# Attention stage of a graph-and-experts tower in units of 512 tokens, four in flight, with its rows as fp16 pairs

## The chip, the cores and the metric

One core of a Trainium2 chip runs the whole kernel in one launch. The metric is the device time of one execution in microseconds (us), median of several runs. The engines named are TensorE (PE, with its weight loads as PEld), VectorE (DVE), ScalarE (ACT), GpSimd (POOL), and the queue of SyncE (SP), which issues DMAs.

## The reference

The input is 128 x 64 frames of 75 nodes with 3 channels. Three graph layers (channels 3, 128, 128, 64) and a mean over the nodes give h, 8192 tokens of 64 channels. Then, in the reference (cut):

```python
h = h + attn(layernorm(h));  h = h + ffn(layernorm(h))
# attn: 128 sequences of 64 tokens
q, k, v = x @ Wq.T, x @ Wk.T, x @ Wv.T
logits = q k^T, zero above the diagonal;  a = relu(logits) / max(row index, 1)
out = (a @ v) @ Wo.T
# ffn: 8 experts, 64 -> 256 -> 64, exact gelu
top_w, top_i = top_k(x @ Wg + bg, 2);  top_w = softmax(top_w)
out = sum over the two chosen experts of top_w * (gelu(x @ W1[e] + b1[e]) @ W2[e] + b2[e])
```

## The kernel before, in words

Everything lives in one function, `build`, with one block of code per engine. The engines meet only at semaphores: `wait_ge` waits, `then_inc` signals. Each engine runs its own instructions in the written order, so an instruction that waits holds all that stand behind it. There are three stages.

- Start and graph layers. SP's queue issues the loads in a written order: the first weights, the 20 parts of x, `xcur` (L369), the list `LATE` of weights for later stages (L376, ten DMAs, among them wq, wk, wv and wg), the expert weights and biases (L378, L381), then seven DMAs of the split adjacency into `ablk` (L386) and four of `w0b` (L389), which the first products read. Then 205 iterations of eight groups of five frames, with PE as the fullest engine. The result is `hbar`, 128 channels by tokens.
- Attention and gates. A tile is 128 tokens (two sequences), a quad is four tiles (512 tokens), a round is two quads, and there are eight rounds. DVE first prepares the later weights (L827 to L857: maxima, powers of two as scales, the fp16 high and low parts of the expert weights, the bias rows), and only then begins the rounds. In a round, everything in fp32: POOL copies `hbar` to `hb` (L452), PE multiplies by w2 (L1140), DVE adds the bias (L882), takes mean and variance of eight tiles (L888, L891, L897), centres (L900), makes the inverse root in four small steps after ACT's square root (L902 to L908), and scales (L936). PE transposes (L1147), ACT copies (L576), PE forms x M (L1151), x N (L1156), the logits (L1161) and the context (L1168), with ACT's copies between (L579, L581) and DVE's relu, mask and row weight in one instruction (L941). DVE adds the residual (L948), POOL keeps it (L458), and a second norm and scaling follow (L888 to L908, L955), a second transpose (L1177), ACT's copies (L587, L588), the low part on DVE (L968) and the gate logits (L1182). For each tile DVE then finds the two best of eight experts with the max and index instructions (`choose`, L916 to L927), one round late.
- Experts. DVE turns the chosen pairs into weights (L988 to L1002), during which PE may already run the first `z_product`s (L1199). Then 16 quads of 16 half experts, with ACT (gelu and high part, L602 and L607), DVE (high and low part, L1011 and L1015) and PE (L1199, L1210, L1217) in step. POOL sums the parts (L477, L484, L486), and SP writes them out.

## Time and profile before

| what | value |
|---|---|
| median of three runs | 2899.66 us (2899.45 to 2900.66) |
| profiled execution, whole time | 2899.95 us |
| its span from first to last instruction | 2898.1 us |
| graph layers end, attention's first DVE instruction | about 2345 us, 2370.59 us |
| last gate logits copied (L916 ends) | 2598.18 us |
| experts' first DVE split (L1011) | 2606.41 us |
| mean granted TensorE clock | 0.952 of full |

The page gives each engine's busy time and its busy share in 40 slices of 72.45 us; the line PEclk is the granted clock in tenths. A timeline row is: start, length, engine, line, operation, output from inputs, count, and in brackets the idle time of that engine before it with what ended it. A row of costs by line gives count, total busy time, mean length in ns and idle time before. A share on the page is an average over the whole span; a stage is read from its own window.

### The profile page before, as it was taken

The numbers are of one execution on the slowest core, as the hardware profiler recorded it, in microseconds if no ns is written. First come the engines' busy times: TensorE is split into PE (matmuls) and PEld (weight loads), VectorE is DVE, ScalarE is ACT, GpSimd is POOL, SyncE is SP. The second block draws the span as 40 slices with busy tenths as digits, with TensorE's granted clock in tenths as the row PEclk, the third lists the DMA queues.
The fourth block names the chain that finished last, engine by engine and source line by source line (L and its number), as shares of the span: only waits on it lengthen the run. The fifth ranks groups of instructions, "written<-read, shape, count | busy, mean of one in ns | idle before, by whom it ended". The sixth has DMA issues, their size and how long they took to land.

```text
span 2898.1 us, 98198 instructions
## 1 busy us (share of the span) xinstructions
PE 2719.8 (94%) x29467; PEld 2221.3 (77%) x29467; DVE 2690.6 (93%) x5357; ACT 2528.4 (87%) x6069; POOL 1931.4 (67%) x2168
## 2 busy tenths in 40 slices
PE   1999999999999999999999999999999968978887
PEld 1888888888888888888888888888888847764444
DVE  7999999999999999999999999999999976559998
ACT  1999999999999999999999999999999932129998
POOL 0878787878888888878787878788888830002332
PEclk9999999999999999999999999999999965559999
DMA  6000000000000000000000000000000000000000
GB/s 140 10 10 10 10 10 10 9 10 10 10 10 10 10 10 10 10 10 10 10 10 10 10 10 9 10 10 10 10 10 10 10 2 0 0 0 6 7 7 10
DMA packets 150247, 34.48 MB, mean 12 GB/s; under 512 B 147833, under 2 KB 148345, under 8 KB 150101
## 3 DMA queue, kind: packets, MB, share of 16 engines
q1 hardware_dynamic: 148933, 33.64, 5.9%
q10 hardware_dynamic: 1296, 0.63, 0.1%
q8 instruction: 8, 0.13, 0.0%
q14 instruction: 10, 0.08, 0.0%
HBM read 9.81 MB, written 2.10 MB: 4 GB/s over the span
## 4 chain that ended last, share of the span: by engine, by line
PE 83%; issue 8%; DVE 4%; POOL 3%; SPq 1%; DMA 1%; ACT 0%; POOLq 0%; DVEq 0%; ACTq 0%
PE bank L1062 39%; PE bank L1078 27%; PE bank L1050 10%; POOL xs L477 2%; PE bank L1044 1%; PE bank L1168 1%; PE bank L1151 1%; PE bank L1156 1%; PE bank L1161 1%; DMA xcur<-xs 1%; DVE xs L888 1%; PE bank L1147 1%; SPq L365 0%; POOL xs L484 0%; POOL xs L486 0%
## 5 line engine op out<-in xcount | busy, mean ns | idle before, releaser
L418 POOL TENSOR_TENSOR ptlo<-pt,pthi 128x375 f16<-128x375 f32 x1640 | 1459.8, 901 | 464.8 <-ACT pthi L516 464.7
L1062 PE MATMUL bank<-ablk,h0hi 125*128 125x150 f16 (+1 forms) x9840 | 1292.5, 239 | 0.9 <-DVE h0lo L754 0.9
L1062 PE MATMUL bank<-ablk,h0lo 125*128 125x150 f16 (+1 forms) x4920 | 1127.6, 239 | 0.0
L754 DVE SCALAR_TENSOR_TENSOR h0lo<-bank,h0hi 125x384 f16<-125x384 f32 x1640 | 906.0, 553 | 63.3 <-ACT h0hi L511 7.7
L516 ACT ACTIVATE pt<-bank 128x375 f32<-128x375 f32 x1640 | 802.8, 490 | 74.0 <-PE bank L1062 3.4
L1062 PEld LDWEIGHTS bank<-ablk,h0hi 125*128 125x128 f16 x9840 | 839.0, 97 | 3.3 <-DVE h0lo L754 1.2
L511 ACT ACTIVATE h0hi<-bank 125x384 f16<-125x384 f32 x1640 | 829.3, 506 | 11.2 <-PE bank L1050 11.1
L516 ACT ACTIVATE pthi<-bank 128x375 f16<-128x375 f32 x1640 | 800.3, 488 | 0.0
L766 DVE SCALAR_TENSOR_TENSOR q<-bank,col,abar 128x375 f32<-128x375 f32 x1230 | 738.6, 600 | 1.1 <-PE bank L1078 0.9
L1050 PEld LDWEIGHTS bank<-w0b,yt 72*128 72x128 f16 x4920 | 400.1, 99 | 225.9 <-DMA yt<-ylo 67.3
L777 DVE TENSOR_REDUCE hbar<-q 128x750 f32 (+1 forms) x615 | 568.2, 924 | 0.2
L1050 PE MATMUL bank<-w0b,yt 72*128 72x128 f16 x4920 | 547.8, 219 | 7.0 <-DMA w0b<-w0x 6.8
L1078 PE MATMUL bank<-pthi,w1shi 128*128 128x375 f16 x1640 | 531.4, 324 | 1.4 <-POOL ptlo L418 1.3
L1078 PE MATMUL bank<-ptlo,w1shi 128*128 128x375 f16 x1640 | 528.8, 322 | 0.0
L1078 PE MATMUL bank<-pthi,w1slo 128*128 128x375 f16 x1640 | 527.4, 322 | 0.0
L1062 PEld LDWEIGHTS bank<-ablk,h0lo 125*128 125x128 f16 x4920 | 472.3, 96 | 3.3
L428 POOL TENSOR_TENSOR qaway<-h1away,abar 128x375 f32<-128x375 f32 x410 | 404.2, 986 | 0.0
L524 ACT ACTIVATE h1away<-bank,col 128x375 f32<-128x375 f32 x410 | 240.9, 588 | 0.0
L1078 PEld LDWEIGHTS bank<-ptlo,w1shi 128*128 128x128 f16 x1640 | 158.5, 97 | 104.2 <-issue 0.2
L777 DVE TENSOR_REDUCE hbar<-qaway 128x375 f32 (+1 forms) x410 | 218.9, 534 | 0.0
L1217 PEld LDWEIGHTS bank<-xs 128*128 128x128 f16 x3072 | 116.7, 99 | 122.3 <-DVE xs L1015 105.3
L477 POOL TENSOR_TENSOR xs<-xs 128x512 f32<-128x512 f32 x48 | 60.7, 1265 | 217.5 <-DVE xs L1025 217.5
(204 smaller groups left out, 2230.5 us busy)
## 6 DMA issues: line engine op xcount, KB each, us to landing
yt<-yhi SPq DMA_DIRECT2D x816, 8.8 KB
yt<-ylo SPq DMA_DIRECT2D x816, 8.8 KB
xs<-in_x SPq DMA_DIRECT2D x20, 360.4 KB, 18.2
xcur<-xs SPq DMA_DIRECT2D x205, 35.2 KB, 2.2
out<-xs SPq DMA_DIRECT2D x16, 128.0 KB, 2.0
ew<-in_ew SPq DMA_DIRECT2D x3, 512.0 KB
bn1row<-in_bn1t ACTq DMA_DIRECT2D x1, 320.0 KB, 5.2
bn2row<-in_bn2t ACTq DMA_DIRECT2D x1, 160.0 KB, 7.5
```

The costliest lines, as they stand in the source:

```text
L418: pool.tensor_tensor(ptlo[:, s % PBUF, :], pt[:, s % PBUF, :], pthi[:, s % PBUF, :], ALU.subtract)\
L428: pool.tensor_tensor(qaway[:, k, :], h1away[:, :], abar[:, :, :].rearrange("p f u -> p (f u)"), ALU.mult).then_inc(away_q, 1)
L477: pool.tensor_tensor(part(0), part(0), part(k), ALU.add).then_inc(d_pool, 1)
L511: act.activation(h0hi[:, s % HBUF, :], bank[s % 2][0:BLOCK, 0:BLOCKS * C], ACT.Relu).then_inc(hi_done, 1)
L516: act.activation(dst[:, s % PBUF, :], bank[2 + s % 2][:, 0:GROUP], ACT.Copy, scale=PSCALE)\
L524: act.activation(h1away[:, :], bank[4 + s % 2][:, 0:GROUP], ACT.Relu, bias=cols["beta1"])\
L754: v.scalar_tensor_tensor(h0lo[:, s % HBUF, :], bank[s % 2][0:BLOCK, 0:BLOCKS * C], 0.0, h0hi[:, s % HBUF, :], ALU.max, ALU.subtract).then_ ...
L766: v.scalar_tensor_tensor(q[:, NEAR.index(s), :], bank[4 + s % 2][:, 0:GROUP], c["nbeta1"], abar[:, :, :].rearrange("p f u -> p (f u)"), AL ...
L777: v.tensor_reduce(frames, src[:, k:k + n, :].rearrange("p g (f u) -> p (g f) u", u=V), X, ALU.add)\
L1050: mm = pe.matmul(bank[s % 2][:, b * C:(b + 1) * C], yt[:, n:n + P], w0b[:, r * C:(r + 1) * C], start=True, stop=True, skip_group_check=True)
L1062: mm = pe.matmul(bank[2 + s % 2][:, c0:c0 + width], h[:, s % HBUF, b * C:(b + 1) * C], a[0:BLOCK, ABASE[b]:ABASE[b] + width], start=first, ...
L1078: mm = pe.matmul(bank[4 + s % 2][:, 0:GROUP], w[:, :], p[:, s % PBUF, :], start=(w is w1shi and p is pthi), stop=(p is ptlo))
```

## The change

What it does, part by part:

- The attention stage works on units of one quad. A phase of the new loop handles up to five units at different ages: the youngest (`first`), then `second`, `third`, `last`, and `after` for the gate logits. There are 20 phases for 16 units. Each engine has its own written order inside a phase. PSUM banks 2k and 2k+1 belong to unit k of four.
- The normalized rows are split into a high and a low fp16 part side by side (ACT high, POOL low), so that one fp16 transpose of 128 columns turns both, and the products with M, N and the gate matrix run in fp16, twice, with high and low weights. The products with w2 (`h_product`) and of attention with values (`context`) stay fp32.
- The mask is a large negative value, added in PSUM by one bf16 product ahead of the logits; relu is on ACT. The row weight moves behind the context product (`share`).
- Centring and scaling of both norms move from DVE to POOL. POOL's copy of the residual goes.
- The gate logits of all tiles are kept, and the two best experts are found in one batch of wide instructions after the last phase, where the max and index instructions per tile stood in each round. The first `z_product` waits for the first step of it, ACT's first gelu for its 14th.
- In the preparation ACT makes the high fp16 parts of the expert weights and DVE the low parts straight from the fp32 weights; scales and parts for M, N and the gate matrix are added. `s_ready` comes later in it.
- On SP's queue `LATE` loses four DMAs, and nine are added behind the wait for `s_asplit`, ahead of `ablk`.

The diff, cut to its core:

```diff
...
-        LATE = [(causal, "causal"), (iota8, "iota8"), (w2, "w2"), (wq, "wq"), (wk, "wk"), (wv, "wv"), (wot, "wot"),
-                (wg, "wg"), (eb1, "eb1"), (ew2, "ew2")]
+        LATE = [(causal, "causal"), (iota8, "iota8"), (w2, "w2"), (wot, "wot"), (eb1, "eb1"), (ew2, "ew2")]
...
+            for k in range(2):
+                for t, name in ((wq, "wq"), (wk, "wk"), (wv, "wv")):
+                    sp.dma_start(t[:, k * D:(k + 1) * D], dram[name]).then_inc(s_late, 16)
+                sp.dma_start(wg[k * D:(k + 1) * D, :], dram["wg"][0:D, :]).then_inc(s_late, 16)
+            sp.dma_start(bg[:, :, :], dram["wg"][D:D + 1, :].partition_broadcast(P)).then_inc(s_late, 16)
...
+            def phase(quad):
+                ahead = quad(-1)
+                if ahead:
+                    hb_copy(*ahead)
+                first, last = quad(0), quad(3)
+                if last:
+                    n, k = last
+                    done(pool, f_ag, n, QUAD)
+                    free(pool, f_hi, n, 2)
+                    free(pool, f_lo, n, 2)
+                    center(n, k, x2, h2_of(n), norms[1]).then_inc(f_xc, 1)
+                if first:
+                    n, k = first
+                    done(pool, e_ag, n, QUAD)
+                    free(pool, e_hi, n, 2)
+                    free(pool, e_lo, n, 2)
+                    center(n, k, xn, hs[k], norms[0]).then_inc(e_xc, 1)
+                if last:
+                    n, k = last
+                    done(pool, f_rs, n)
+                    done(pool, f_xc, n)
+                    scale(x2, norms[1], k).then_inc(f_xn, 1)
+                if first:
+                    n, k = first
+                    done(pool, e_rs, n)
+                    done(pool, e_xc, n)
+                    scale(xn, norms[0], k).then_inc(e_xn, 1)
+                if last:
+                    n, k = last
+                    done(pool, f_hi, n)
+                    split = halves(x2hl[k % 2])
+                    pool.tensor_tensor(split[:, :, 1, :], by_tile(x2[k % 2]), split[:, :, 0, :], ALU.subtract)\
+                        .then_inc(f_lo, 1)
+                if first:
+                    n, k = first
+                    done(pool, e_hi, n)
+                    split = halves(xhl[k % 2])
+                    pool.tensor_tensor(split[:, :, 1, :], by_tile(xn[k % 2]), split[:, :, 0, :], ALU.subtract)\
+                        .then_inc(e_lo, 1)
+
+            def hb_copy(n, k):
+                free(pool, e_h, n, 2)
+                pool.tensor_copy(hb[k % 2], hbar[:, bass.ds(n * QTOK, QTOK)]).then_inc(e_hb, 1)
...
+            act.activation(w1hi, ew1[:, :], ACT.Copy, scale=cols["s1"]).then_inc(s_whi, 1)
+            act.activation(w2hi, ew2[:, :], ACT.Copy, scale=cols["s2"]).then_inc(s_whi, 1)
+            def phase(quad):
+                first, second, third, last = [quad(g) for g in range(4)]
+                if last:
+                    n, k = last
+                    done(act, f_ve, n)
+                    act.activation(norms[1][k]["rs"], norms[1][k]["ve"], ACT.Sqrt).then_inc(f_rt, 1)
+                if second:
+                    n, k = second
+                    done(act, e_t, n)
+                    free(act, e_v, n, 2)
+                    act.activation(xt[k % 2], xbank(k)[:, 0:QTOK // 2].bitcast(F16), ACT.Copy).then_inc(e_xt, 1)
+                if third:
+                    n, k = third
+                    done(act, e_l, n)
+                    free(act, e_c, n, 2)
+                    act.activation(attn[k % 2], xbank(k)[:, :], ACT.Relu).then_inc(e_at, 1)
+                    done(act, e_v, n)
+                    act.activation(vo[k % 2], ybank(k)[:, QUAD * D:2 * QUAD * D], ACT.Copy).then_inc(e_vo, 1)
+                if first:
+                    n, k = first
+                    done(act, e_ve, n)
+                    act.activation(norms[0][k]["rs"], norms[0][k]["ve"], ACT.Sqrt).then_inc(e_rt, 1)
+                if second:
+                    n, k = second
+                    done(act, e_s, n)
+                    act.activation(shi[k % 2], xbank(k)[:, :], ACT.Copy, scale=STOP).then_inc(e_shi, 1)
+                if last:
+                    n, k = last
+                    done(act, f_xn, n)
+                    free(act, f_t, n, 2)
+                    act.activation(halves(x2hl[k % 2])[:, :, 0, :], by_tile(x2[k % 2]), ACT.Copy).then_inc(f_hi, 1)
+                if first:
+                    n, k = first
+                    done(act, e_xn, n)
+                    free(act, e_t, n, 2)
+                    act.activation(halves(xhl[k % 2])[:, :, 0, :], by_tile(xn[k % 2]), ACT.Copy).then_inc(e_hi, 1)
+                if last:
+                    n, k = last
+                    done(act, f_t, n)
+                    act.activation(xn2t[:, bass.ds(n * QTOK, QTOK)], xbank(k)[:, 0:QTOK // 2].bitcast(F16), ACT.Copy)\
+                       .then_inc(f_x2t, 1)
+
...
+            for k, p, scale in ((0, "p1", "s1"), (1, "p2", "s2"), (3, "pm", "km"), (4, "pn", "kn"), (5, "pgw", "kg")):
                 power_of_two(c[p], wtop[:, k:k + 1])
                 link(v.reciprocal(c[scale], c[p]))
                 link(v.tensor_scalar(c[scale], c[scale], HTOP, None, ALU.mult))
+            for src, hi, lo, scale in ((mp, mhi, mlo, "km"), (np_, nhi, nlo, "kn"), (wg[:, :], ghw, glw, "kg")):
+                link(v.tensor_scalar(hi[:, :], src, c[scale], None, ALU.mult))
+                link(v.scalar_tensor_tensor(lo[:, :], src, c[scale], hi[:, :], ALU.mult, ALU.subtract))
...
+            def stats(n, k, src, norm, bs, ag, ve):
+                for t in range(QUAD):
+                    v.bn_stats(norm[k]["bn"][:, 6 * t:6 * t + 6], src[:, ch4(t)]).then_inc(bs, 1)
+                alone(v, bs, (RING + n + 1) * QUAD)
+                for t in range(QUAD):
+                    v.bn_aggr(norm[k]["mv"][:, 2 * t:2 * t + 2], norm[k]["bn"][:, 6 * t:6 * t + 6]).then_inc(ag, 1)
+                done(v, ag, n, QUAD)
+                var = norm[k]["mv"].rearrange("p (t s) -> p t s", s=2)[:, :, 1]
...
+            def phase(quad):
+                first, second, third, last, after = [quad(g) for g in range(5)]
+                if after:
+                    n, k = after
+                    done(v, f_g, n)
+                    v.tensor_tensor(gl[:, bass.ds(n * QUAD * E, QUAD * E)].rearrange("p (t e) -> p t e", e=E),
+                                    xbank(k)[:, QUAD * D:QUAD * D + QUAD * E].rearrange("p (t e) -> p t e", e=E),
+                                    bg[:, :, :].broadcast_to([P, QUAD, E]), ALU.add).then_inc(f_gl, 1)
+                if first:
+                    n, k = first
+                    done(v, e_h, n)
+                    free(v, e_xc, n, RING)
+                    v.tensor_tensor(by_tile(hs[k]), by_tile(ybank(k)[:, 0:QUAD * D]),
+                                    bias2[:, :].unsqueeze(1).broadcast_to([P, QUAD, D]), ALU.add).then_inc(e_hs, 1)
+                chains = []
+                if last:
+                    n, k = last
+                    chains.append(root_steps(n, k, norms[1], f_rt, f_nw, f_rs))
+                    for step in chains[0]:
+                        step()
+                if first:
+                    n, k = first
+                    alone(v, e_hs, RING + n + 1)
+                    stats(n, k, hs[k], norms[0], e_bs, e_ag, e_ve)
+                if second:
+                    n, k = second
+                    done(v, e_shi, n)
+                    v.scalar_tensor_tensor(slo[k % 2], xbank(k)[:, :], STOP, shi[k % 2], ALU.mult, ALU.subtract)\
+                     .then_inc(e_slo, 1)
+                if first:
+                    n, k = first
+                    for step in root_steps(n, k, norms[0], e_rt, e_nw, e_rs):
+                        step()
+                if third:
+                    n, k = third
+                    done(v, e_c, n)
+                    v.scalar_tensor_tensor(h2_of(n), ybank(k)[:, 0:QUAD * D], share[:, :], hs[k], ALU.mult, ALU.add)\
+                     .then_inc(e_h2, 1)
+                    alone(v, e_h2, RING + n + 1)
+                    stats(n, k, h2_of(n), norms[1], f_bs, f_ag, f_ve)
+
...
+            def pick_top(scores, value, hits):
+                step(v.tensor_tensor(same3, scores, wide(value), ALU.is_equal))
+                step(v.tensor_tensor(same3, same3, places, ALU.mult))
+                step(v.tensor_reduce(spot, same3, X, ALU.min))
+                step(v.tensor_tensor(hits, places, wide(spot), ALU.is_equal))
+
+            done(v, f_gl, QUADS - 1)
+            step(v.tensor_reduce(top1, gl3, X, ALU.max))
+            pick_top(gl3, top1, wd3)
+            step(v.scalar_tensor_tensor(gl2, wd, -3.0e38, gl, ALU.mult, ALU.add))
+            step(v.tensor_reduce(top2, gl23, X, ALU.max))
+            v.tensor_tensor(gap, top2, top1, ALU.subtract).then_inc(c_gap, 1)
+            pick_top(gl23, top2, hit3)
...
+            def logits(n, k):
+                done(pe, e_slo, n)
+                pe.matmul(xbank(k)[:, :].rearrange("p (t l) -> p t l", t=QUAD), ident_b[:, :],
+                          barred[:, :].unsqueeze(1).broadcast_to([P, QUAD, TILE]), start=True, stop=False,
+                          skip_group_check=True)
+                for t in range(QUAD):
+                    for part in (shi, slo):
+                        mm = pe.matmul(xbank(k)[:, tok4(t)], xt[k % 2][:, tok4(t)], part[k % 2][:, tok4(t)],
+                                       start=False, stop=(part is slo), skip_group_check=True)
+                    if t == QUAD - 1:
+                        mm.then_inc(e_l, 1)
+                    for w in (nhi, nlo):
+                        mm = pe.matmul(ybank(k)[:, QUAD * D + t * D:QUAD * D + (t + 1) * D], xt[k % 2][:, tok4(t)],
+                                       w[:, :], start=(w is nhi), stop=(w is nlo), skip_group_check=True)
+                mm.then_inc(e_v, 1)
...
+            def phase(quad):
+                first, second, third, last, after = [quad(g) for g in range(5)]
+                if after:
+                    gates(*after)
+                if first:
+                    h_product(*first)
+                if second:
+                    n, k = second
+                    done(pe, e_lo, n)
+                    free(pe, f_gl, n, RING)
+                    turn_over(n, k, xhl, e_t)
+                if third:
+                    logits(*third)
+                if second:
+                    s_product(*second)
+                if third:
+                    context(*third)
+                if last:
+                    n, k = last
+                    done(pe, f_lo, n)
+                    turn_over(n, k, x2hl, f_t)
+
...
-            pe.wait_ge(b_x2l, QUADS)
-            pe.wait_ge(b_top, 2 * ROUNDS)
+            pe.wait_ge(f_x2t, RING + QUADS)
+            pe.wait_ge(c_dve, 1)
```

## Rows read from the trace of the kernel before

**Rows 1.** The page: engines' busy time, and granted clock in 40 slices.

```profile
PE 2719.8 (94%) x29467; PEld 2221.3 (77%) x29467; DVE 2690.6 (93%) x5357; ACT 2528.4 (87%) x6069; POOL 1931.4 (67%) x2168
...
PEclk9999999999999999999999999999999965559999
```

**Rows 2.** Windows: stretch, length, busy per engine, then granted clock, DMA share, GB/s.

```profile
2376.00:2388.00 12.00, 12.00 (x43) 8.39 (x41) 0.69 (x1) 3.02 (x6) 0.00 (x0) 0.50 0.00 0
...
2612.00:2614.00 2.00, 2.00 (x23) 1.18 (x21) 1.26 (x3) 1.86 (x4) 0.00 (x0) 0.69 0.02 4
```

**Rows 3.** Timeline of SP's queue and of PE at the start.

```profile
43.02 0.56 SPq L376 DMA_DIRECT2D causal<-in_causal  x1
...
51.78 6.17 SPq L386 DMA_DIRECT2D ablk<-asplit  x7
...
62.51 0.80 PE L1050 MATMUL bank<-w0b,yt 72*128 72x128 f16 x6 [6.76 <-DMA w0b<-w0x]
```

**Rows 4.** Timeline of the preparation ahead of the attention stage.

```profile
2354.59 1.41 DVE L835 TENSOR_SCALAR ew<-ew,col 128x2048 f32<-128x2048 f32 x1
...
2357.29 2.58 DVE L837 TENSOR_TENSOR xs<-ew,xs 128x2048 f16<-128x2048 f32 x1
2358.32 2.02 POOL L452 COPY xs<-hbar 128x512 f32 x1 [0.59 <-PE bank L1140]
...
2370.59 0.76 DVE L882 TENSOR_TENSOR xs<-bank,bias 128x256 f32<-128x256 f32 x2 [0.15 <-DVE xs L857]
```

**Rows 5.** Timeline of one attention round of two quads.

```profile
2459.58 1.89 PE L1147 MATMUL bank<-ident,xs 128*64 128x128 f32 x8 [1.23 <-DVE xs L936]
...
2467.01 0.38 ACT L581 ACTIVATE xs<-bank 128x256 f32<-128x256 f32 x1 [3.01 <-PE bank L1156]
...
2474.13 0.42 DVE L948 TENSOR_TENSOR xs<-xs,bank 128x256 f32<-128x256 f32 x1 [1.21 <-PE bank L1168]
2474.74 0.40 POOL L458 COPY xs<-xs 128x256 f32 x1 [22.82 <-DVE xs L948]
...
2475.59 3.62 PE L1140 MATMUL bank<-w2s,xs 128*128 128x64 f32 x16
...
2476.29 1.11 DVE L888 BATCH_NORM_STATS2 xs<-xs 128x6 f32<-128x64 f32 x8
...
2477.56 0.64 DVE L891 BATCH_NORM_AGGREGATE xs<-xs 128x2 f32<-128x6 f32 x8 [0.16 <-DVE xs L888]
...
2486.27 0.20 DVE L902 RECIPROCAL xs<-xs 128x8 f32<-128x8 f32 x1
...
2487.11 0.76 DVE L936 TENSOR_TENSOR xs<-xs 128x256 f32<-128x256 f32 x2
```

**Rows 6.** Costs by line and form, attention rounds: count, busy us, mean ns, idle.

```profile
L587 ACT ACTIVATE xs<-bank 64x512 f32<-64x512 f32 x16 | 9.4, 588 | 27.6 <-PE bank L1177 27.6
L452 POOL COPY xs<-hbar 128x512 f32 x12 | 7.4, 619 | 11.6 <-PE bank L1140 11.6
...
L968 DVE SCALAR_TENSOR_TENSOR xs<-bank,xs 64x512 f16<-64x512 f32 x4 | 2.7, 693 | 2.1 <-ACT xs L588 2.0
```

**Rows 7.** The same view, experts' stage: POOL's elementwise work.

```profile
L484 POOL TENSOR_TENSOR xs<-xs 128x256 f32<-128x256 f32 x16 | 11.6, 724 | 2.6 <-POOL xs L477 2.5
```

**Rows 8.** Timeline from the last gate logits to the experts' first products.

```profile
2597.99 0.19 DVE L916 COPY xs<-bank 128x32 f32<-128x32 f32 x1 [1.27 <-PE bank L1182]
...
2600.75 4.42 PE L1199 MATMUL bank<-xs 128*128 128x512 f16 x10 [2.80 <-DVE xs L927]
...
2602.26 0.69 DVE L998 TENSOR_TENSOR xs<-iota,xs 128x512 f32<-128x512 f32 x1
...
2606.41 0.75 DVE L1011 TENSOR_SCALAR xs<-bank,col 128x512 f16<-128x512 f32 x1
...
2608.48 0.85 PE L1217 MATMUL bank<-xs 128*128 128x64 f16 x12
```

More of the change, by code:

```diff
@@ L470, in part @@
+            done(pool, e_h2, QUADS - 1)
             def part(k):
@@ L592, in _ @@
+            phases(act, phase)
             act.wait_ge(c_gap, 1)
-            act.activation(egap, gap, ACT.Exp).then_inc(c_exp, 1)
-            act.wait_ge(c_dve, 3)
+            act.activation(egap, gap, ACT.Exp, scale=cols["kgi"]).then_inc(c_exp, 1)
+            act.wait_ge(c_dve, 14)
             act.activation(egap, den, ACT.Gelu)
@@ L857, in _ @@
             link(v.memset(pick[0:3, :], 1.0))
+            link(v.tensor_scalar(iotam, iota8[:, :], -float(E), None, ALU.add))
             v.sem_inc(s_b2, 1)
[L861 to L873 removed]
@@ L980, in _ @@
+            phases(v, phase)
             n = [0]
@@ L1186, in _, with h_product, turn_over @@
-            h_product(0)
-            with pe.Fori(0, ROUNDS - 1) as j:
-                body(j)
-            body(ROUNDS - 1, last=True)
+            def h_product(n, k):
+                done(pe, e_hb, n)
+                free(pe, e_h2, n, RING)
+                for t in range(QUAD):
+                    mm = pe.matmul(ybank(k)[:, ch4(t)], hb[k % 2][:, tok4(t)], w2s[:, :], start=True, stop=True,
+                                   skip_group_check=True)
+                mm.then_inc(e_h, 1)
+            def turn_over(n, k, src, out_sem):
+                dst = xbank(k)[:, 0:QTOK // 2].bitcast(F16)
+                for t in range(QUAD):
+                    mm = pe.transpose(dst[:, tok4(t)], src[k % 2][:, tok4(t)], ident16[:, :])
+                mm.then_inc(out_sem, 1)
```

473 lines of the change are left out of this document (198 added, 275 removed).

## The prediction, made before the changed kernel was run

> **What bounds the kernel now.** I read the page first: PE, DVE and ACT are all near nine tenths busy, and the granted clock is full but for slices 33 to 36 [rows 1]. Those slices are the attention stage, so the share of the whole span says little, and the stage was read alone. In a window inside a round PE is busy for all of 12.00 us at a clock of 0.50, which is 1.2 GHz, while DVE works 0.69 us and ACT 3.02 us [rows 2]. So for most of a round PE works alone, on fp32 products at half clock: eight products of 64 columns take 3.62 us, and eight transposes 1.89 us [rows 5]. In the rest of the round DVE's norm chain runs while PE stands. The stage goes from DVE's first bias addition at 2370.59 [rows 4] to the copy of the last gate logits at 2597.99 + 0.19 [rows 8], which is 227.6 us, or 14.2 us for each of the 16 quads. The graph layers and the experts are not edited, so the change is worth what happens in these 227.6 us, plus three edges of it: the start, the preparation and the choice of experts.
>
> **The new phase.** Work is in PE's order, at half clock, since half clock is what every row of the stage shows. Columns of fp16 cost what ten products of 512 cost, 4.42 / 10 less the tail, 0.427 each [rows 8]: 0.107 for 128 columns, 0.053 for 64. The 12 products of 64 columns that take 0.85 with their tail are at most 0.071 each [rows 8], so 64 columns or fewer are bounded by 0.053 and 0.071.
> - PE: gates, 8 products of 8 columns, at 0.06: 0.48. h_product, four fp32 products, half of 3.62: 1.81 [rows 5]. Four fp16 transposes: 0.43. Logits with mask: 0.43 + 8 x 0.107 + 8 x 0.053 = 1.71. s_product, two of 512: 0.85. Sum 5.28, at which s is there. Then context, 1.81, and the second transposes, 0.43. Total 7.5, against 14.2 now.
> - DVE: bias 0.42, as one addition of 256 columns [rows 5]. A root chain is 0.84, from the start of the reciprocal at 2486.27 to the scaling at 2487.11 [rows 5]. Statistics of four tiles are half of 1.11, a wait of 0.16, half of 0.64 and a step of 0.2: 1.24 [rows 5]. The low part of s is 0.69 [rows 6]. Two roots, two statistics, two additions of 0.42, the low part and the gate addition of 0.2: 5.9.
> - ACT: four copies of 512 columns at 0.59 [rows 6], three of 256 at 0.38 [rows 5], two roots of 0.2 (as small as DVE's reciprocal of 0.20 [rows 5]): 3.9.
> - POOL: six elementwise works of 256 columns at 0.72 [rows 7] and one copy at 0.62 [rows 6]: 4.9.
>
> No engine is full at 11, so the engines do not set the phase; the written orders do. The loop is this. PE may start the gates only when ACT's last copy of the phase before is done; h_product follows at 0.48 and ends at 2.29. A hand-over costs 0.19 from DVE to POOL (2474.55 to 2474.74 [rows 5]); from PE to ACT or DVE I take 0.25, an estimate, slightly above it. DVE adds the bias from 2.54 to 2.96, makes the root of `last` to 3.80 and the statistics of `first` to 5.04. ACT has meanwhile copied xt (2.97 to 3.56), waited for the logits (4.3), done relu to 5.17, vo to 5.55, the root of `first` to 5.8, and only then takes the high part of s, to 6.38, though s was there at 5.28. DVE's low part ends at 7.15, its root of `first` at 7.99. POOL scales `first`, 0.19 + 0.72, to 8.90, and only behind it makes the low part of `last`, 0.08 + 0.72, to 9.70. PE turns it, to 10.2, and ACT copies it, 0.25 + 0.59, to 11.07. That releases the next gates: 11.1 us per phase. The low part of `first` and DVE's second statistics (to 9.7) lie beside it.
>
> **Fill and drain.** There are 20 phases. The first four hold three gaps in which one unit goes alone through root, POOL's scaling, ACT, POOL, PE, ACT, PE, ACT, DVE. Laid out with the same prices, unit 1's root ends at 9.9, unit 2's at 17.6, unit 3's at 25.3, and the fourth phase at 28.3. Twelve full phases follow, 12 x 11.1 = 133.2. The last four have no new unit; their ends come at 6.9, 13.1, 18.5 and, with gates and addition, 19.5. Together 28.3 + 133.2 + 19.5 = 181.0 against 227.6: a gain of 46.6. The fill and drain may be off by 4 us either way.
>
> **The choice of experts.** Now it is 8.42 us from the last gate logits to DVE's first split (2597.99 to 2606.41 [rows 8]), the last round's choose included; in the other rounds choose lies beside PE's products, so taking it away there buys nothing in that cover. The new batch has 15 wide steps of 512 elements. One such step is 0.69 [rows 8], with 0.03 for the wait on itself 0.72, in sum 10.8. Three small steps at 0.2 and a reciprocal of 64 columns, which lies between 0.2 and 0.69 and is taken at 0.5, add 1.1, and the addition of the last logits 0.2: 12.1. DVE comes to its first split 3.7 us later, with nothing to hide it, since PE, ACT and DVE all start the experts from it. Bounds 2 and 6. The first products wait one step only, and then have over 10 us for work that takes 4.42 [rows 8].
>
> **The preparation.** The scaling and the cast of the expert weights leave DVE: 2354.59 to 2357.29 for 2048 columns [rows 4], half as much for 1024, 4.05 in all, besides a memset and two small copies, say 0.8. ACT's two passes stand beside the new scales. Added are 30 small steps, less the copies 28, at 0.2: 5.6. Net +0.7; bounds -1 and +3. The low parts keep their length (2.58 [rows 4]). PE waits for s_ready, but DVE has the bias rows to make behind it, as long as the first h_product needs.
>
> **The start.** This edit looks free and is not. SP's queue issues 15 DMAs from 43.02 to 51.78, 0.584 each, then without a gap the seven of `ablk` and the four of `w0b` [rows 3]. PE's first products of the graph layers, at 62.51, end an idle time of 6.76 us put down to w0b's DMA [rows 3]. The change puts nine issues there and takes four away. Five times 0.584 is +2.9 us on the path of everything behind; bounds 1.5 and 4.4 (5 x 6.17 / 7 [rows 3]).
>
> **Sum.** 46.6 - 3.7 - 0.7 - 2.9 = 39.3. The profiled execution took 2899.95 us, its span 2898.1, and the 1.85 around it stays. 2899.95 - 39.3 = 2860.7; it stands 0.3 above the median, so 2860.
>
> [...] PE was busy in 12.00 of 12.00 us at 0.50, and again in 2.00 of 2.00 us where the clock rose from half to full inside the experts' start, 0.69 on average [rows 2]. So a busy engine alone did not raise the clock. [...] On POOL: a copy that takes 0.619 on average [rows 6] took 2.02 while DVE ran an operation with two inputs in SBUF [rows 4]. The Trainium skill, page "SBUF — State Buffer", section "Who interferes with whom", limits this to DVE work with two SBUF inputs or in a two-port mode; by it the long DVE works of the new phase, which read PSUM or one input, block nothing, and the third rival's time would not come about.
>
> **The rivals.**
> 1. The clock rises to 2.4 GHz in the attention phases. For it: fp16 with 512 columns replaces weight-bound fp32. Against: PE works 7.5 of 11.1 us, less than now, with stops behind the context, and now it stays at half in every slice. All PE terms halve: gates 0.24, h_product to 1.14, statistics to 3.9, ACT's high part to 4.7, low part 5.5, root 6.3, POOL 7.2 and 8.0, transposes 8.3, copy 9.1. So 12 x 9.1 + 42 = 151 for the stage, 30 us less: 2831.
> 2. Hand-overs are longer. About ten lie in the loop. At 0.2 more each, a phase has 13.1, 24 us more: 2884. For it: every instruction now waits on a semaphore of another engine; against: the 0.19 of rows 5.
> 3. POOL is blocked by DVE, and the kernel is slower. If each of its seven works loses the 1.40 that separates 2.02 from 0.62 [rows 4, 6], it has 6 x 2.12 + 2.02 + 7 x 0.08 = 15.3 us per phase and becomes the bound. That is 12 x 4.2 = 50 more: 2911. It decides from 39.3 / 12 + 11.1 = 14.4 us per phase on. Against it: DVE's operations with two SBUF inputs are of four columns here, and the 2.58 us operation that blocked the copy is gone from the loop.
> 4. The change does not overlap: POOL's or ACT's order holds each unit until the one before has passed, and a phase costs what a quad costs now, 14.2. Then nothing moves, about 2897.
>
> **Chances.** Forecast 0.60, rival 1 0.18, rival 2 0.15, rival 3 0.05, rival 4 0.02. A measurement of this kernel tells 0.2% from no change, 5.8 us. Faster 0.93, same 0.02, slower 0.05. The forecast's own range from the edges' bounds and a phase of 10.6 to 11.8 is 2850 to 2872. The range from 2828 to 2884 holds it, rival 1 for the greater part and half of rival 2: about 0.83.
>
> **What would show it.** Right: starts of h_product 11.1 us apart at clock 0.50; POOL's scaling ended by DVE's root; the gates waiting for ACT; w0b's products near 65.4; 12.1 us from the last gate addition to L1011's successor. Wrong: a clock of 1.00 in the stage; POOL's works over 1 us each; phases over 13 us; PE waiting for DVE where I have ACT's order; or a start that stays at 62.5.

## The result and the profile after

| | before | after |
|---|---|---|
| median of four runs each | 2900.16 us (2899.45 to 2901.53) | 2851.49 us (2850.78 to 2852.22) |
| ratio, with 95% interval | | 0.983 (0.982 to 0.984) |
| profiled execution, its span | 2899.95, 2898.1 | 2850.78, 2849.0 |
| mean granted TensorE clock | 0.952 | 0.967 |

The kernel is 48.7 us faster. It was forecast at 2860, with 2828 to 2884 as the range. The span fell by 49.1 us, and the two traces split this at four marks: DVE's `w2s` (the end of the graph layers), its first bias addition, its last gate addition and its first split in the experts.

| stretch | before | after | change | forecast |
|---|---|---|---|---|
| start and graph layers | 2345.09 | 2350.00 | +4.9 | +2.9 |
| preparation | 25.5 | 27.3 | +1.8 | +0.7 |
| attention | 227.6 | 167.9 | -59.7 | -46.6 |
| choice of experts | 8.4 | 12.1 | +3.7 | +3.7 |
| experts | 291.7 | 291.8 | 0 | 0 |

The page of the kernel after, to lay beside [rows 1]:

```profile
PE 2643.2 (93%) x29483; PEld 2152.9 (76%) x29483; DVE 2661.4 (93%) x5181; ACT 2545.1 (89%) x6119; POOL 1978.1 (69%) x2248
...
PEclk9999999999999999999999999999999995569999
```

The shares look as before. Only the slices below full clock are one fewer, because the stage is shorter. Windows of the kernel after (columns as in [rows 2]), two of 40 us and three short ones inside one phase:

```profile
2400.00:2440.00 40.00, 30.58 (x201) 24.51 (x200) 21.37 (x120) 12.93 (x33) 15.59 (x27) 0.50 0.00 1
2440.00:2480.00 40.00, 29.05 (x194) 23.16 (x193) 20.68 (x113) 14.18 (x36) 16.64 (x28) 0.63 0.00 0
...
2470.00:2473.00 3.00, 2.91 (x20) 2.03 (x17) 1.63 (x10) 1.91 (x5) 1.19 (x2) 0.58 0.00 0
2473.00:2476.00 3.00, 0.55 (x6) 0.24 (x5) 2.14 (x14) 0.91 (x2) 2.33 (x4) 0.99 0.00 0
2476.00:2479.00 3.00, 2.69 (x20) 2.64 (x21) 0.32 (x2) 0.20 (x2) 0.66 (x2) 0.50 0.00 0
```

No engine is full: PE, the fullest, works 30.58 of 40 us. The start, on the timeline, answers to [rows 3]:

```profile
43.22 0.56 SPq L431 DMA_DIRECT2D causal<-in_causal  x1
...
47.63 0.59 SPq L437 DMA_DIRECT2D wq<-in_wq  x1
...
53.53 2.05 SPq L441 DMA_DIRECT2D eb<-in_eb  x3
55.62 6.16 SPq L446 DMA_DIRECT2D ablk<-asplit  x7
...
66.33 0.80 PE L1164 MATMUL bank<-w0b,yt 72*128 72x128 f16 x6 [11.05 <-DMA w0b<-w0x]
```

PE's first product is 3.8 us later than before (62.51), ended by the same wait for the DMA of w0b, as forecast. One phase, from gates to gates, on the timeline (it answers to [rows 5]):

```profile
2435.09 0.19 PE L1294 MATMUL bank<-ghw,xs 128*128 128x8 f16 x1 [0.91 <-ACT xs L714]
...
2435.68 1.94 PE L1251 MATMUL bank<-w2s,xs 128*128 128x64 f32 x8
2437.66 0.42 DVE L1049 TENSOR_TENSOR xs<-bank,bias 128x256 f32<-128x256 f32 x1 [1.64 <-PE bank L1251]
...
2439.68 0.60 ACT L690 ACTIVATE xs<-bank 128x512 f32<-128x512 f32 x1 [1.00 <-PE bank L1273]
2440.18 0.38 ACT L692 ACTIVATE xs<-bank 128x256 f32<-128x256 f32 x1
...
2440.64 0.60 ACT L700 ACTIVATE xs<-bank 128x512 f16<-128x512 f32 x1
...
2440.70 1.94 PE L1286 MATMUL bank<-xs 128*128 128x64 f32 x8
...
2441.27 0.69 DVE L1064 SCALAR_TENSOR_TENSOR xs<-bank,xs 128x512 f16<-128x512 f32 x1 [1.22 <-ACT xs L700]
2441.88 0.17 DVE L1021 RECIPROCAL xs<-xs 128x4 f32<-128x4 f32 x1
...
2442.71 0.61 POOL L514 TENSOR_TENSOR xs<-xs 128x256 f32<-128x256 f32 x1 [1.60 <-DVE xs L1033]
2443.28 0.67 POOL L548 TENSOR_TENSOR xs<-xs 128x256 f16<-128x256 f32 x1
2444.01 0.61 PE L1258 MATMUL bank<-ident,xs 128*128 128x128 f16 x4 [1.37 <-POOL xs L548]
2444.76 0.60 ACT L714 ACTIVATE xs<-bank 128x512 f16 x1 [0.98 <-PE bank L1258]
2445.52 0.19 PE L1294 MATMUL bank<-ghw,xs 128*128 128x8 f16 x1 [0.90 <-ACT xs L714]
```

Follow the brackets from the bottom up. The gates wait for ACT's copy, ACT for PE's transposes, those for POOL's low part. That stands behind POOL's scaling, which waits for DVE's root. The root stands behind DVE's low part of s, and that waits for ACT's high part (L700). ACT comes to it behind relu, vo and a root, and relu waited for the logits, which stand behind h_product and the gates. It is the forecast's loop in the forecast's order: 10.43 us here, against 11.1. One link is tighter than forecast: ACT was to reach the high part 0.5 us after s was there, but here s_product ends at 2440.60 and ACT's root at 2440.65, so PE and ACT are late together. The last gate logits and the end of the batch, which answer to [rows 8]:

```profile
2545.07 0.19 DVE L1042 TENSOR_TENSOR xs<-bank,bg 128x32 f32<-128x32 f32 x1 [3.65 <-PE bank L1294]
2545.30 0.69 DVE L1103 TENSOR_REDUCE xs<-xs 128x64 f32<-128x512 f32 x1
2546.02 0.69 DVE L1097 TENSOR_TENSOR xs<-xs 128x512 f32<-128x512 f32 x1
...
2557.17 0.75 DVE L1125 TENSOR_SCALAR xs<-bank,col 128x512 f16<-128x512 f32 x1
```

A wide step every 0.72 us, and 12.10 us from addition to split.

### The profile page after: what moved, and what is told of

Read it like the earlier page. It is cut to its first block, busy times and chain, and to the rows that moved or that the text cites. A ratio compares the mean times of both kernels' runs of the same rounds, so it can differ in the third digit from the quotient of the medians.

```text
span 2849.0 us, 98352 instructions
## 1 busy us (share of the span) xinstructions
PE 2643.2 (93%) x29483; PEld 2152.9 (76%) x29483; DVE 2661.4 (93%) x5181; ACT 2545.1 (89%) x6119; POOL 1978.1 (69%) x2248
## 4 chain that ended last, share of the span: by engine, by line
PE 82%; issue 8%; POOL 4%; DVE 2%; ACT 1%; SPq 1%; DMA 1%; POOLq 0%; ACTq 0%; DVEq 0%
PE bank L1176 40%; PE bank L1192 28%; PE bank L1164 11%; POOL xs L580 2%; PE bank L1158 1%; DMA xcur<-xs 1%; PE bank L1251 1%; PE bank L1258 1%; PE bank L1273 0%; POOL xs L587 0%; SPq L420 0%; POOL xs L589 0%; POOL xs L514 0%; POOL xs L548 0%; ACT xs L714 0%
## 6 DMA issues: line engine op xcount, KB each, us to landing
xs<-in_x SPq DMA_DIRECT2D x20, 360.4 KB, 18.3
```

## The experiments

Theory A is the forecast's own: the start pays for SP's queue, and the stage is a loop of hand-overs through four engines, in which DVE's order (the low part of s ahead of the root of `first`) and half-clock fp32 on the loop cost time, while fp32 beside the loop, and the clock there, cost little. The rivals are named in the expectations. All times are medians. A ratio is to the kernel before on the same chip, its interval is about 0.0015 to each side, and 0.983 is the kernel after.

**1. The start.** The nine DMAs behind those of w0b.

```diff
-            for k in range(2):
-                for t, name in ((wq, "wq"), (wk, "wk"), (wv, "wv")):
-                    sp.dma_start(t[:, k * D:(k + 1) * D], dram[name]).then_inc(s_late, 16)
...
                 sp.dma_start(w0b[r:YUSED:STACK, r * C:(r + 1) * C], w0x[:, :]).then_inc(s_w0b, 16)
+            for k in range(2):
+                for t, name in ((wq, "wq"), (wk, "wk"), (wv, "wv")):
+                    sp.dma_start(t[:, k * D:(k + 1) * D], dram[name]).then_inc(s_late, 16)
...
```

> The changed kernel with its nine added DMAs (wq, wk, wv, wg twice, bg) issued behind w0b's instead of ahead of ablk. Theory A, SP's queue is on the path at the start: PE's first graph-layer product moves from 66.33 us to about 60.3 (nine issues at 0.60 to 0.74 less), and the whole kernel from 2851.5 to about 2845.5, 6 us faster, somewhat less if w0x, which SP then waits for, is late (it is written near 56 us). Rival B, PE waits there for something else (DVE's preparation or x): the first product stays near 66 and the time at 2851. The same nine DMAs then stand ahead of the first y loads; if these matter, half of the gain is lost again.

2847.07 us (2845.92 to 2848.08), ratio 0.9813 (0.9796 to 0.9829): 4.4 less than the kernel after. Its timeline:

```profile
45.05 0.56 SPq L431 DMA_DIRECT2D causal<-in_causal  x1
...
51.54 6.16 SPq L441 DMA_DIRECT2D ablk<-asplit  x7
57.75 3.27 SPq L444 DMA_DIRECT2D w0b<-w0x  x4
61.06 0.55 SPq L448 DMA_DIRECT2D wq<-in_wq  x1
...
62.27 0.80 PE L1165 MATMUL bank<-w0b,yt 72*128 72x128 f16 x6 [6.57 <-DMA w0b<-w0x]
```

PE begins 4.06 us earlier, at 62.27 where 60.3 was expected, and the kernel gains 4.4 where 6 were expected; the two ratios' intervals overlap, so it is the trace that decides. SP's queue came to these loads 1.83 us later than in the kernel after (45.05 against 43.22), because PE's product ahead of them had waited longer for the DMA of `xcur` (to 43.45 against 41.63). Counted from there, PE's first product comes 17.22 us later and not 23.11: 5.89 less, which is what nine issues take. So the price of the start is real. The nine transfers cost nothing visible where they stand now: the graph layers behind them last 2283.1 us, against 2283.7.

**2. DVE's root first.** The four root steps of `first` ahead of the low part of s; the same work.

```diff
+                if first:
+                    n, k = first
+                    for step in root_steps(n, k, norms[0], e_rt, e_nw, e_rs):
+                        step()
                 if second:
                     n, k = second
                     done(v, e_shi, n)
...
```

> The changed kernel with two pieces of DVE's order in a phase exchanged: the four root steps of the youngest unit ahead of the low part of s. No work is added or removed. Theory A, the loop is the chain of written orders: the root starts when ACT's root is ready, some 1.15 us earlier in each phase, POOL, PE and ACT behind it follow, and the phase falls from 10.4 to about 9.3 us: 12 x 1.15 + about 1 in fill and drain, 2851.5 to about 2837. Rival B, an engine's load or its clock sets the phase (PE 7.5 us of work at half clock with its fixed stops): no work changes, so the phase stays at 10.4 and the time at 2851.

2834.86 us (2833.48 to 2836.83), ratio 0.977 (0.9754 to 0.9786). POOL's copies of `hbar` mark the phases. The first and the eleventh in a row of the loop:

```profile
2399.56 0.61 POOL L559 COPY xs<-hbar 128x512 f32 x1
...
2492.32 0.61 POOL L559 COPY xs<-hbar 128x512 f32<-128x512 f32 x1
```

That is 92.76 / 10 = 9.28 us per phase; the same count in the kernel after gives (2506.25 - 2402.75) / 10 = 10.35. An order of two items on one engine was worth 1.07 us in each phase, 16.6 us in all. So the loop does run through the root.

**3. fp32 on the loop.** The product with w2 in bf16.

```diff
-        hb = two(QTOK)
+        hb = [a.bitcast(BF16) for a in two(QTOK // 2)]
...
-... hb[k % 2][:, tok4(t)], w2s[:, :], start=True
+... hb[k % 2][:, tok4(t)], w2b[:, :], start=True
```

> The changed kernel with the product by w2 in the attention stage in bf16 (hb and a bf16 copy of w2s), so that PE's 1.8 us of it become about 0.25; its precision is lost. Theory A, this product lies in the loop, ahead of the bias addition and of the logits: the phase falls by about 1.5, from 10.4 to 8.9, the time to about 2832. Rival B, PE's load sets the phase: the same gain here and in the next kernel. Rival C, the clock: if fp32 products had held it low, the clock of the stage rises towards 1.00 and the gain is over 24 us.

2832.38 us (2831.29 to 2834.16), ratio 0.9762 (0.9746 to 0.9778): 19.1 less, with phases of (2490.63 - 2402.36) / 10 = 8.83 us. The clock did not rise towards 1.00, as rival C had it: 0.60, 0.63 and 0.59 in the three stretches of 40 us from 2400, against 0.50, 0.63 and 0.67 in the kernel after.

**4. fp32 beside the loop.** The context product in bf16.

```diff
-        attn = two(QTOK)
+        attn = [a.bitcast(BF16) for a in two(QTOK // 2)]
...
-        vo = two(QUAD * D)
+        vo = [a.bitcast(BF16) for a in two(QUAD * D // 2)]
```

> The changed kernel with the context product (relu output times values) in bf16, so that PE's other 1.8 us of fp32 become about 0.25; its precision is lost. Theory A: it lies beside DVE's and POOL's part of the loop, so the phase stays at 10.4 and only the drain gains 1 to 3 us: 2849. Rival B, PE's load sets the phase: 1.5 us per phase, 2832, as with the product by w2. Rival C, the clock: rises towards 1.00 as fp32 leaves the middle of the phase, and the time falls by 10 us or more.

2849.93 us (2848.46 to 2850.52), ratio 0.9822 (0.9806 to 0.9838): 1.6 less, at the edge of what can be told. PE then waits 2.94 us for POOL's low part instead of 1.37:

```profile
2444.06 0.40 PE L1258 MATMUL bank<-ident,xs 128*128 128x128 f16 x4 [2.94 <-POOL xs L548]
```

The clock of the same three stretches is 0.54, 0.67 and 0.67, so rival C did not come here either. Runs 3 and 4 make the same kind of product cheaper by the same means, and only the one on the loop pays. PE's time as such is not the bound.

**5. The clock.** Six fp16 products of 256 columns ahead of the context; they are extra and feed nothing.

```diff
                 done(pe, e_vo, n)
+                for _ in range(FILLER):
+                    pe.matmul(ybank(k)[:, QUAD * D:2 * QUAD * D], ident16[:, :], xt[k % 2][:, 0:QUAD * D], start=True,
+                              stop=True, skip_group_check=True)
...
```

> The changed kernel with six further fp16 products of 256 columns per phase on PE, ahead of the context product, into a half bank that nobody reads any more: work for nothing, 1.3 us at half clock, in a place where PE stood idle. It tells what a higher granted clock would be worth and whether dense work brings it. Theory A, the chain: the work lies beside the loop (context then ends near 8.7 us of the phase, the second transposes start at 8.9), so the time stays at 2851 to 2853 if the clock stays. Rival B, a busier PE is granted the full clock through most of the phase: mean clock of the stage from 0.6 to over 0.8, PE's terms ahead of the low part of s halve, the phase falls to about 9 and the time to about 2835.

2850.02 us (2849.63 to 2850.89), ratio 0.9824: 1.5 less. First a window of its trace, then, on its timeline, h_product and the context product, to be laid beside the 1.94 of L1251 and of L1286 above:

```profile
2400.00:2440.00 40.00, 28.33 (x222) 22.63 (x220) 21.43 (x120) 13.73 (x34) 16.39 (x29) 0.71 0.01 1
```

```profile
2435.58 1.94 PE L1252 MATMUL bank<-w2s,xs 128*128 128x64 f32 x8
...
2441.25 1.00 PE L1290 MATMUL bank<-xs 128*128 128x64 f32 x8
...
2443.91 0.61 PE L1259 MATMUL bank<-ident,xs 128*128 128x128 f16 x4 [1.65 <-POOL xs L549]
```

The granted clock of the stretch rises from 0.50 to 0.71 (in the next two stretches of 40 us it is 0.71 and 0.67, against 0.63 and 0.67), the context takes 1.00 us instead of 1.94, and PE then waits for POOL as before. Work thrown in cost nothing, and a faster clock at this place gave nearly nothing: phases of (2505.43 - 2403.65) / 10 = 10.18 us. But in most phases h_product kept its 1.94, so PE's terms on the loop still ran at half clock, and full clock through most of the phase, as rival B had it, did not come. Two phases show what it is worth on the loop. There h_product took 1.18 and 1.08 us (at 2425.91 and 2476.96), and POOL's copies around it stand 9.58 and 9.36 us apart (2424.42 to 2434.00, 2475.57 to 2484.93) instead of 10.2 to 10.4.

**6. The batch alone**, in the kernel before: `choose` reduced to a copy of the logits, and the wide steps at the end.

```diff
-                v.wait_ge(b_gate, 2 * j + k + 1)
...
+                    v.tensor_copy(gl[:, bass.ds((2 * j + k) * QUAD * E, QUAD * E)], bank[4 * k + 3][:, 0:QUAD * E])\
+                     .then_inc(b_gl, 1)
...
+            def pick_top(scores, value, hits):
+                step(v.tensor_tensor(same3, scores, wide(value), ALU.is_equal))
...
```

> The kernel before with one part of the change alone: the two best experts picked in one batch of wide steps after the last round, the max and index instructions per tile gone from the rounds. Theory A: in the rounds the choice lay beside PE's products and its removal gives nothing, at the end the batch takes 12.1 us where 8.4 stood, so 3.7 us slower than before: 2903.5 beside 2899.7. Rival B, the choice was on the path of each round (about 3 us of DVE in eight rounds): 15 to 20 us faster, and then part of the gain of the whole change is the batch's.

2904.38 us (2902.26 to 2908.71), ratio 1.0017 (1.0007 to 1.0027), or +4.05 over the kernel before beside it. Its last gate copy and first split:

```profile
2598.26 0.19 DVE L917 COPY xs<-bank 128x32 f32<-128x32 f32 x1 [1.27 <-PE bank L1184]
...
2610.36 0.75 DVE L1013 TENSOR_SCALAR xs<-bank,col 128x512 f16<-128x512 f32 x1
```

12.10 us again. From the first bias addition to the last gate copy the stage takes 227.5 us (2370.79 to 2598.26), against 227.4 before, so the rounds that the batch empties give nothing back, and this part of the change is a loss by itself.

**7. All orders laid anew**, the same instructions: POOL, ACT and DVE serve `last` ahead of `first` in each phase, PE turns `last` ahead of the context.

```diff
-                if third:
-                    context(*third)
                 if last:
                     n, k = last
                     done(pe, f_lo, n)
                     turn_over(n, k, x2hl, f_t)
+                if third:
+                    context(*third)
...
```

> The changed kernel with all four written orders of a phase laid out anew, same work: POOL finishes the older unit (centre, scale, low part) before it touches the youngest, ACT takes that unit's high part first and its last copy ahead of the youngest's high part, DVE makes its root ahead of the bias addition and the youngest's root ahead of the low part of s, PE turns it ahead of the context product. Theory A, the orders set the phase: the chain through POOL and back goes, and what is late next is PE's own work of 7.5 us at half clock, so the phase falls from 10.4 to about 7.8, with fill and drain some 33 us: 2818. Rival B, the clock also rises because PE no longer stands: 7.0 per phase, 2808. Rival C, DVE's chain (statistics of the older unit to its root) is late next: 8.6 per phase, 2829.

2823.7 us (2820.04 to 2824.34), ratio 0.9735 (0.9718 to 0.9751): 27.8 less, with phases of (2478.19 - 2398.44) / 10 = 7.98 us; 2818 and 7.8 were expected. The chain of this run, a stretch of 8.3 us in order of time (start, length, what):

```profile
2412.03 1.88 PE bank L1278 x8
2414.09 0.50 DVE xs L1065
...
2415.50 0.39 DVE xs L1003 x4
2416.11 0.21 ACT xs L672
2416.35 0.19 DVE xs L1013
2417.20 0.62 POOL xs L514
...
2418.17 0.59 ACT xs L682
2418.80 0.61 PE bank L1255
...
2420.33 1.96 PE bank L1278 x8
```

What comes last now is another loop: context, residual, second norm and POOL's scaling of the older unit, then ACT's copy of xt for a younger one, which stands behind ACT's high part of the older, then s and the next context. So the claim on the orders held, but what is late next is PE's own work only in part. PE is busy 34.49 of the 40 us from 2400; that little is left to gain by order alone is argued from this and was not tried.

**8. Orders, start, and the preparation moved.** Run 7 with edit 1, and DVE's low parts of the expert weights and the bias rows taken out of the preparation and put behind `first`'s root in the first three phases.

```diff
+                    if isinstance(n, int) and n < 3:
+                        spare[n]()
...
```

> The new orders together with the nine DMAs behind w0b's (4.4 us in the run of its own) and with DVE's late preparation (bias rows, low parts of the expert weights, 9 us) moved into the first three phases, where DVE waits for the one unit in flight. Theory A: the gains add, 2818 - 4.4 - about 7 = 2806. Rival B: the moved preparation delays the fill phases as much as it saved, and only the 4.4 come off.

2816.03 us (2814.51 to 2819.0), ratio 0.9706 (0.969 to 0.9722); 2806 was expected, which is 2812 once run 7's measured time stands for its forecast. The trace says why. The preparation is 9.0 us shorter (27.3 to 18.3), but the attention stage takes 146.7 us instead of run 7's 138.1. From the first bias addition to the first phase of the loop it takes 29.2 us instead of 21.7. So most of what was taken out came back in the fill, where one unit goes alone and DVE is on its path.

**9 and 10. The same work in the drain, and not moved.** In run 7 DVE stands 2.95, 4.30 and 3.65 us in the last four phases, each time waiting for another engine. Run 9 puts the moved work there; run 10 is run 7 with the start edit only.

```diff
+                    if isinstance(second[0], int) and second[0] == QUADS - 1:
+                        spare[0]()
...
+                    if isinstance(n, int) and n == QUADS - 1:
+                        bias_rows()
+                        split_low(ew2[:, :], w2hi, w2lo, "s2")
                     done(v, e_c, n)
...
```

> Where DVE's work on the expert weights and bias rows can be hidden. In the run with it in the fill phases the preparation got 9.0 us shorter (27.34 to 18.31) and fill and drain 8.6 longer. In the same orders without that move DVE stands three times in the drain: 2.95 us ahead of the last unit's low part, 4.30 ahead of its addition behind the context, 3.65 ahead of the last gate logits. Here the low part of the first expert weights (1.85) goes into the first, the bias rows and the low part of the second weights (2.8 + 1.85) into the second, the rest (2.3) into the third. Theory A (idle time ahead of a wait for another engine costs nothing to fill, while the fill phases are DVE's own chain): the stage grows by 0.3 only, so 9.0 - 0.3 less than these orders with the start edit: 2823.7 - 4.4 - 8.7 = 2811, bounds 2808 and 2814. Rival D (DVE's work slows POOL's or ACT's on the last unit's path as much): no gain over the fill version, 2816.

> The laid-anew orders with only the nine DMAs moved behind w0b's. Theory A (the start's cost adds to all else, since graph layers and attention follow each other): 2823.7 - 4.4 = 2819.3. Rival E (part of it is lost, since the run with all edits came 3.7 above the sum of its parts and that loss lies in the start): 2821 to 2823.

Run 9: 2812.19 us (2810.66 to 2812.85), ratio 0.9699 (0.9682 to 0.9715). Run 10: 2819.0 us (2816.12 to 2819.79), ratio 0.9725 (0.9708 to 0.9741), as theory A had it. The median of run 9 also fits theory A, but its trace does not: the stage is 143.4 us, 5.1 more than run 10's 138.3, where 0.3 was expected. By POOL's copies of `hbar`, 2.0 of this lies in ten phases of the loop (81.2 against 79.1 us), where the two kernels run the same code; the five traces of runs 7 to 11 lie anywhere from 79.1 to 81.2 there, so this is put down to spread. The fill is 0.8 shorter and the drain 3.8 longer. The timeline of run 9 shows the greater part of these 3.8:

```profile
2485.40 2.34 DVE L986 SCALAR_TENSOR_TENSOR xs<-ew,col,xs 128x2048 f16<-128x2048 f32 x1
2485.56 2.65 POOL L515 TENSOR_TENSOR xs<-xs 128x256 f32<-128x256 f32 x1 [0.63 <-DVE xs L1033]
...
2490.99 0.69 DVE L1072 SCALAR_TENSOR_TENSOR xs<-bank,xs 128x512 f16<-128x512 f32 x1 [3.24 <-ACT xs L698]
```

POOL's scaling took 2.65 us instead of 0.61, and ended 0.47 us after DVE's long operation with two inputs in SBUF. This is the mechanism of the prediction's third rival, met outside the loop. DVE itself was idle for 3.24 us behind it.

**11. Not beside POOL.** In run 9, that DVE operation waits until POOL is done.

```diff
+                        done(v, f_lo, last[0])
                         spare[0]()
```

> Only the first of the moved pieces changes its place: DVE's low part of the first expert weights (2048 columns, two inputs in SBUF, 2.34 us) waits until POOL has made the low part of the unit before, where in the drain version it began together with POOL's scaling, which took 2.65 us instead of 0.61. Theory F (DVE's operation held POOL, and POOL the last unit): POOL's scaling is 0.61 again, DVE's operation about 1.85, DVE's low part of s follows it some 1.7 us earlier than in the drain version, 2812.2 - 1.7 = 2810.5. Theory G (the scaling was long for another reason, or the delay is hidden behind other work): scaling still over 1 us, or time unchanged at 2812 or above, since the new wait only delays DVE.

2811.51 us (2810.86 to 2812.78), ratio 0.9696 (0.9683 to 0.9709). The timeline:

```profile
2485.98 0.61 POOL L515 TENSOR_TENSOR xs<-xs 128x256 f32<-128x256 f32 x1 [0.63 <-DVE xs L1033]
...
2487.82 2.35 DVE L986 SCALAR_TENSOR_TENSOR xs<-ew,col,xs 128x2048 f16<-128x2048 f32 x1 [1.92 <-POOL xs L534]
2490.21 0.69 DVE L1073 SCALAR_TENSOR_TENSOR xs<-bank,xs 128x512 f16<-128x512 f32 x1
```

POOL's work is 0.61 again, so theory F holds for its cause: the same DVE operation, moved behind POOL's work, no longer stretches it. A wait that idles DVE for 1.92 us made what follows earlier: counted from the low part of s one phase before, the next one comes 1.2 us earlier than in run 9, where 1.7 was expected. From that mark (2480.72 in run 9, 2481.15 here) to the last gate addition (2507.03, 2505.41) run 9 takes 26.31 us and this one 24.26. DVE's operation lasts 2.35 either way; it was expected at 1.85 alone. In the medians the gain is 0.7, which a spread of 2 us cannot tell. The whole stage took 140.2 us, still 1.9 more than run 10's. This version has the lowest median, 40 us under the kernel after.

## Why the prediction came out right, point by point

- **The account.** By its terms the forecast was 10 us too cautious, in three places: attention 13.1 better, start 2.0 and preparation 1.1 worse. -39.3 - 13.1 + 3.1 = -49.3, against the span's -49.1. That the last two went the other way brought the sum 3.1 us nearer to the result, which is luck.
- **The phase.** 11.1 was foreseen, 10.3 is the mean from 2403.6 to 2527.4 (123.8 / 12), so 9.4 of the 13.1 are here, and the phase lies below the forecast's own bounds of 10.6 to 11.8. The loop is right in order and in members, as runs 2, 3 and 4 show, and the terms were a little large. ACT's works of 0.60 follow each other at 0.50 and not at 0.59 (2439.68 to 2440.18 above). DVE's four steps of a root take 0.72, not 0.84; they have four columns, and those that were priced had eight. POOL's works take 0.61 and 0.67, not 0.72, and follow at 0.57. In sum ACT's high part of s ends 0.23 us earlier than laid out (6.15 from the phase's start), though PE has s at 5.51 and not at 5.28. From there DVE's low part and root take 0.22 less (to 7.54), POOL's hand-over, scaling and low part 0.4 less (to 8.86, 1.32 and not 1.71). ACT's copy to the next gates takes 0.16 that I had left out.
- **Fill and drain.** 28.3 and 19.5 were foreseen; 26.3 (the first addition to the gates of the fifth phase) and 17.9 came out. They are made of the same terms.
- **The choice of experts.** +3.7, exact in both kernels that have it (run 6). That the emptied rounds give nothing back was right as well.
- **The start.** The mechanism is right (run 1), its size was short. The step at fault is the price of 0.584, a mean over fifteen different issues: the nine that were added take (53.53 - 47.63) / 9 = 0.66 each, the four that went took 0.57 each, and the seven of `ablk` begin 3.84 us later than before (51.78 to 55.62), PE 3.82. Of this 0.2 is not the edit's. The load of `causal`, the first of the list, was issued anywhere from 42.47 to 45.59 us in the thirteen traces. From there to PE's first product it takes 19.49 us in the two kernels with the old order, 22.95 to 23.12 in the six with the new one, and 17.22 to 18.18 in the five with the nine DMAs behind. So the edit costs 3.5 to 3.6, and run 1 took back more than that, the whole price of nine issues, since it did not put the other four back. The graph layers end another 1.1 us later. They are edited nowhere and last 2281.7 to 2284.8 us in the thirteen traces, so 1.1 is within their spread.
- **The preparation.** +1.8 where 0.7 stood, inside its bounds. DVE runs through it almost without a stop in both kernels, so it can be taken apart. What went is 6.2 us and not 4.85, since the memset and the two small copies took 1.8 from start to start and not 0.8. The 30 added steps take about 7.6 us, 0.25 each and not 0.2, since those of 64 to 128 columns are 0.22 to 0.35 long. The rest is a wait of 0.50 for PE ahead of the sum for `bias`.
- **Rival 1, the clock.** It came in part. In the first phases of the loop the clock stays at 0.50. From about 2451 on the granted clock is 0.99 to 1.00 for some 3 us of each phase, though in the very stretch in which PE works 0.55 of 3.00 us, and it is 0.50 again when the next fp32 products come. PE had worked 2.91 of 3.00 us just before that rise, but 2.94 and 2.83 of 3.00 us from 2404 to 2410 brought none, and no run settles what brings it. Rival 1 halved all PE terms. In fact it was chiefly the context that shrank, from 1.94 to 1.50 in later phases, off the loop, while h_product stayed at 1.94, and the phase went from 10.43 to 10.26. Run 5 shows that a higher clock beside the loop is worth under 2 us. On the loop it is worth more, some 0.8 us in each of the two phases of run 5 that had it there, but no run has it throughout.
- **Rival 2** (longer hand-overs) and **rival 4** (no overlap) did not come: the hand-overs in the rows above take 0.04 to 0.16 us (PE's product with w2 to DVE 0.04, DVE to POOL 0.08, PE to ACT 0.14), against the 0.19 and 0.25 that were priced, and four units do overlap, at 10.3 us per phase and not 14.2.
- **Rival 3.** Not in the loop, where POOL's works are 0.61 and 0.67 each. The reason given for that (no long DVE operation with two inputs in SBUF) is borne out by runs 9 and 11, where one such operation stretched a POOL work by 2.04 us. The Trainium skill, page "SBUF — State Buffer", section "Who interferes with whom", says that such an instruction contends with a GpSimd one that reads SBUF; the traces agree, at 2.65 against 0.61 us.

## What to carry to other kernels

When no engine is full, walk the loop backwards through the brackets and ask of every engine on it what stands ahead of the critical item in its written order: here the order alone was worth 28 us, more than half of what the whole rebuild had brought. Work that is cheap to move is not free where a single unit fills a pipeline (run 8), and an idle engine is not free to use if its work slows a neighbour's beside it (run 9). A DMA issue costs its queue 0.6 us here even if nobody wants the data yet, so look at what PE's first wait names before adding loads ahead of it. And read a stretch from its own start: in run 1 an effect of 5.9 us looked like 4.1, because a load ahead of it had landed 1.8 us later.

## What the runs showed of the hardware that was not expected

- From about 2451 on, a granted clock of full speed for some 3 us in each phase just when PE mostly stands, and half clock at the next burst (windows 2473:2476 and 2476:2479 above). Before the change the attention stage has 0.50 in every window of 40 us, also where PE works 37.04 of them.
- The start is not the same in each execution: the load of `causal` was issued between 42.47 and 45.59 us in thirteen traces, with the same loads written ahead of it.
- ACT's works that read PSUM follow each other 0.50 us apart though each is shown as 0.60 long, and POOL's 0.57 apart at 0.61: ends and starts overlap, so a sum of lengths overstates a queue of short works.
- A POOL work of 0.61 us became 2.65 beside a DVE operation with two SBUF inputs of 2.34 us, while the DVE operation kept its length. Waiting for POOL first was the better order.
